# Splitting the edge features in PSUM: raw transposes, a subtraction on TensorE, both parts written by ScalarE

**Profiler page.** One profiled execution on the slowest core, in us unless ns is written; L12 is line 12 of the kernel. 1 busy time (PEld: TensorE's weight loads), 2 busy tenths in 40 slices (PEclk: granted clock), 3 DMA queues, 4 the chain that ended last, 5 costly groups with the idle time before them and its releaser, 6 DMA issues.

```text
span 590.6 us, 7069 instructions
## 1 busy us (share of the span) xinstructions
PE 516.7 (87%) x2545; PEld 421.2 (71%) x2545; DVE 452.4 (77%) x687; ACT 370.4 (63%) x382; POOL 199.3 (34%) x157
## 2 busy tenths in 40 slices
PE   4775697789999999999999999999996769999995
PEld 2543586677887787778778778778784557888884
DVE  7987726299878978888887887897885587677575
ACT  1624426298887987987888798798755622543340
POOL 2317537633534733753653563400033010000001
PEclk9988598797999999999999999999998869999998
DMA  8911045622323422422422432303201944665300
GB/s 245 268 26 36 1 140 181 178 61 82 103 75 108 124 71 89 142 71 72 141 82 82 120 106 71 108 0 125 107 1 57 324 121 149 194 212 176 110 32 37
DMA packets 38509, 65.40 MB, mean 111 GB/s; under 512 B 11156, under 2 KB 19608, under 8 KB 38488
## 3 DMA queue, kind: packets, MB, share of 16 engines
q1 hardware_dynamic: 28888, 33.66, 18.3%
q0 software_dynamic: 9600, 31.46, 17.9%
HBM read 63.54 MB, written 1.57 MB: 110 GB/s over the span
## 4 chain that ended last, share of the span: by engine, by line
PE 33%; DVE 25%; ACT 24%; issue 13%; POOL 2%; DMA 2%; DVEq 0%; ACTq 0%; SPq 0%
PE pg L1031 7%; DVE pre L1290 6%; ACT t L575 5%; ACT t L577 5%; PE pc L876 4%; ACT t L573 4%; PE pb L1007 4%; ACT h_hi L584 4%; PE pa L1007 4%; DVE t L1259 3%; DVE m_lo L1281 3%; ACT m_hi L591 2%; ACT t L553 2%; PE pg L888 2%; POOL edge_rows L442 2%
## 5 line engine op out<-in xcount | busy, mean ns | idle before, releaser
L442 POOL DMA_INDIRECT edge_rows<-xs_rows,idx_rows x60 | 78.9, 1314 | 134.3 <-PE pa L854 107.5
L876 PE MATMUL pc<-w_hi,h_hi 128*128 128x512 f32 x232 | 93.4, 403 | 3.0 <-DVE pre L1290 3.0
L876 PE MATMUL pc<-w_lo,h_hi 128*128 128x512 f32 x232 | 91.6, 395 | 0.0
L876 PE MATMUL pc<-w_hi,h_lo 128*128 128x512 f32 x232 | 91.6, 395 | 0.0
L442 POOL DMA_INDIRECT edge_rows<-xd_rows,idx_rows x60 | 75.3, 1256 | 19.4 <-issue 18.0
L575 ACT ACTIVATE t<-t 128x1024 f32<-128x1024 f32 x64 | 67.5, 1055 | 5.6 <-DVE t L1253 4.6
L553 ACT ACTIVATE t<-pre 128x1024 f32<-128x1024 f32 x32 | 33.9, 1060 | 59.1 <-DVE pre L1290 59.1
L577 ACT ACTIVATE t<-t 128x1024 f32<-128x1024 f32 x64 | 67.9, 1061 | 2.0
L888 PE MATMUL pg<-m_hi,ohd 128*128 128x512 f32 x128 | 52.5, 410 | 17.2 <-DVE m_lo L1281 17.2
L1249 DVE TENSOR_SCALAR t<-t 128x1024 f32<-128x1024 f32 x64 | 44.4, 693 | 21.4 <-ACT t L553 20.8
L1259 DVE SCALAR_TENSOR_TENSOR t<-t,pre 128x1024 f32<-128x1024 f32 x32 | 39.2, 1225 | 27.4 <-ACT t L577 27.4
(11 more groups left out here) (295 smaller groups left out, 1171.5 us busy)
## 6 DMA issues: line engine op xcount, KB each, us to landing
fw_raw<-in_L_ffn_W_dram SPq DMA_DIRECT2D x16, 1024.0 KB, 7.3
w_sb<-in_L_gnn_W_dram SPq DMA_DIRECT2D x2, 2048.0 KB, 10.5
ea_raw<-in_edge_attr_dram SPq DMA_DIRECT2D x4, 512.0 KB, 7.7
fb_rows<-in_L_ffn_b_dram SPq DMA_DIRECT2D x8, 256.0 KB, 6.1
w_sb<-in_L_gnn_weight_dram SPq DMA_DIRECT2D x1, 1024.0 KB, 9.0
w_raw<-in_L_gnn_W_dram SPq DMA_DIRECT2D x1, 1024.0 KB, 7.8
w_sb<-in_L_gnn_W_dram SPq DMA_DIRECT2D x1, 1024.0 KB, 11.4
edge_rows<-xs_rows,idx_rows POOLq DMA_INDIRECT x60, 3.8
```

The source lines that it names most:

```text
L442: pool.indirect_dma_start(edge_rows[:, s % 2, which, t, :], None, (xs_rows, xd_rows)[which][:, :], bass.IndirectOffsetOnAxis(idx_rows[:, w ...
L876: last = pe.matmul(dest[:, j, :], a[:, parity, k, at], b[:, k, :], start=n == 0, stop=n == 3 * DC - 1)
```

**Starting point.**

- median of 3 runs: 591.65 us (591.41 to 592.51)
- the profiled execution's own time: 592.59 us
- its span: 590.6 us
- busy: TensorE, VectorE, ScalarE, GpSimd: 87%, 77%, 63%, 34% of the span
- counting matmuls end, the counts are copied: 41.1 us
- convolution ends: 49.7 us
- first z operation starts: 62.7 us
- z times w1 starts: 71.4 us
- ScalarE's last copy of xd, before its store: 82.8 us
- last operand of the second gathered edge step lands: 106.9 us
- granted TensorE clock, mean of 57 to 69 us: 0.50

**Task.**

```python
x = x + gcn(layernorm(x), adjacency(src, dst), weight, bias)      # adjacency counted from the edges
x = x + bit_ffn(layernorm(x))
z = layernorm(x)
edge_feat = concat([z[src], z[dst], edge_attr])                   # 8192 x (512 + 512 + 64)
messages  = mish(mish(edge_feat @ W1 + b1) @ W2 + b2)
agg       = segment_sum(messages, dst)
u         = mish(concat([z, agg]) @ W3 + b3)
x = x + layernorm(z + u @ W4 + b4) * gamma + beta
x = x + moe_ffn(layernorm(x))                                     # 64 experts, top 2
```

**Modification.** TensorE transposes the raw edge features, 512 pairs of edges at a time (two blocks of edges side by side in one group), twice, into two PSUM banks. ScalarE writes the first bank to `eaT`'s upper half, rounded. A matmul of that with a negated identity then adds minus the high part to the second bank, and ScalarE writes what is left to the lower half. The load of a raw chunk is in four pieces instead of one. GpSimd makes the negated identities, no longer any part of the edge features; its subtractions for `w1` and `w1c` come at other places, and the one for `w2` is VectorE's.

```diff
 gpsimd
+            for half in range(2):
+                pool.affine_select(out=minus_raw[:, half, :], in_=zeros_pp[:, :], compare_op=ALU.not_equal, fill=-1.0,
+                                   base=half * EA, pattern=[[-1, P]], channel_multiplier=1).then_inc(minus_made, 1)
...
-            ea_low(0)
-            ea_low(1)
+            inverse_root(deg[:, :], deg_ready, 1, dinv[:, :], dinv_ready)
+            w1_low(0)
             pool.wait_ge(w_hi_ready, 1)
             pool.tensor_tensor(w1c_lo[:, :], w1c_raw[:, :], w1c_hi[:, :].bitcast(F32), ALU.subtract).then_inc(w_lo_ready, 1)
-            w1_low(0)
-            inverse_root(deg[:, :], deg_ready, 1, dinv[:, :], dinv_ready)
-            ea_low(2)
-            ea_low(3)
+            inverse_root(var_eps[:, 1, :], var_ready, 2, rstd[:, 1, :], rstd_ready)
+            inverse_root(var_eps[:, 2, :], var_ready, 3, rstd[:, 2, :], rstd_ready)
+            pool.wait_ge(z_ready, NC)
             w1_low(1)
-            inverse_root(var_eps[:, 1, :], var_ready, 2, rstd[:, 1, :], rstd_ready)
-            for e in range(4, NT // AT - 1):
-                ea_low(e)
-            inverse_root(var_eps[:, 2, :], var_ready, 3, rstd[:, 2, :], rstd_ready)
-            ea_low(NT // AT - 1)
-            pool.wait_ge(w_hi_ready, 2)
-            pool.tensor_tensor(w2_lo[:, :, :], w2_raw[:, :, :], w2_hi[:, :, :].bitcast(F32), ALU.subtract).then_inc(w_lo_ready, 1)
 scalar
+            def ea_high(g):
+                act.wait_ge(eaT_ps, g + 1)
+                for half in range(2):
+                    act.activation(eaT[0:EA, bass.ts(2 * g + half, 4 * P)], ea_bank(g, 0)[half * EA:half * EA + EA, :],
+                                   ACT.Copy).then_inc(ea_hi_ready, 1)
+
+            def ea_low(g):
+                act.wait_ge(ea_lo_ps, g + 1)
+                for half in range(2):
+                    act.activation(eaT[EA:P, bass.ts(2 * g + half, 4 * P)], ea_bank(g, 1)[half * EA:half * EA + EA, :],
+                                   ACT.Copy).then_inc(eaT_ready, 1)
...
-            ea_out(2)
-            ea_high(4)
-            ea_out(3)
-            ea_high(5)
+            ea_high(3)
+            for g in (3, 4, 5):
+                ea_high(g + 1)
+                ea_low(g)
 
             act.wait_ge(x2_coefs, 1)
...
-            ea_out(4)
-            ea_high(6)
-            ea_out(5)
             ea_high(7)
-            ea_out(6)
+            ea_low(6)
+            ea_low(7)
 tensor
+            def ea_transposes(g, part, stop):
+                for j in range(4):
+                    last = pe.matmul(ea_bank(g, part)[:, j * P:(j + 1) * P], ea_raw[:, g // 2 % 2, g % 2, j].rearrange("p h a -> p (h a)"),
+                                     ident[:, :], start=j == 0, stop=stop and j == 3, is_transpose=True)
+                return last
...
+            def ea_low_part(g):
...
+                ea_transposes(g, 1, False)
+                for half in range(2):
+
+                    pe.wait_ge(ea_hi_ready, 2 * g + half + 1)
+                    last = pe.matmul(ea_bank(g, 1), minus_eye[0:EA, half, :], eaT[0:EA, bass.ts(2 * g + half, 4 * P)],
+                                     start=False, stop=half == 1)
+                last.then_inc(ea_lo_ps, 1)
...
-            for e in range(2, NT // AT - 1):
-                ea_transposes(e)
+            for g in (4, 5, 6, 7):
+                ea_raw_part(g)
+                ea_low_part(g - 1)
+            ea_low_part(7)
...
-            ea_transposes(NT // AT - 1)
 vector
-            onehot_pair(1)
+            onehots_of(2, 0)
 
             dve.wait_ge(rstd_ready, 1)
             dve.scalar_tensor_tensor(out=xn_shift[:, :], in0=moments[:, 0, :, 0], scalar=-1.0, in1=rstd[:, 0, :],
                                      op0=ALU.mult, op1=ALU.mult).then_inc(xn_coefs, 1)
+            onehots_of(3, 1)
...
                 dve.tensor_tensor(xd_lo[:, c, :], pg[:, c, :], xd_hi[:, c, :].bitcast(F32), ALU.subtract).then_inc(xw_lo, 1)
+                if c == 0:
+                    dve.wait_ge(w_hi_ready, 2)
+                    dve.tensor_tensor(w2_lo[:, :, :], w2_raw[:, :, :], w2_hi[:, :, :].bitcast(F32), ALU.subtract).then_inc(w_lo_ready, 1)
```

More of the change, by code:

```diff
@@ L150, in gnn_ffn_stack @@
         oh_d = nc.alloc_sbuf_tensor_at("oh_d", [P, 2, CT, N], BF16, offset=rows_at + 2 * CT * N * 2)
-        ea_hl = nc.alloc_sbuf_tensor_at("ea_hl", [P, 2, AT, 2, EA], F32R, offset=ohd_at)
+        minus_eye = nc.alloc_sbuf_tensor_at("minus_eye", [P, 2, P], F32R, offset=ohd_at)
+        minus_raw = nc.alloc_sbuf_tensor_at("minus_raw", [P, 2, P], F32, offset=ohd_at + 2 * P * 4)
         xs_hi = nc.alloc_sbuf_tensor_at("xs_hi", [P, NC, D], F32R, offset=over + DC * SE * 4)
@@ L156, in gnn_ffn_stack @@
         w2_raw = nc.alloc_sbuf_tensor_at("w2_raw", [P, DC, D], F32, offset=rows_at + 3 * DC * D * 4)
-        ea_raw = nc.alloc_sbuf_tensor_at("ea_raw", [P, 2, 2 * AT, EA], F32, offset=xs_at)
+        ea_raw = nc.alloc_sbuf_tensor_at("ea_raw", [P, 2, 2, AT // 2, 2, EA], F32, offset=xs_at)
         cursor[0] = shared
@@ L236, in l1_banks, with ea_bank @@
             return ((pa, pb), (pg, pa))[s][half] if isinstance(s, int) and s < 2 else l1_ps[half]
+        ea_groups = E // (AT * P)
+        def ea_bank(g, part):
+            return (pg if g in (4, 6) else pb)[:, part, :]
         def l2_banks(s, half, final):
@@ L258, in gnn_ffn_stack @@
         pool_link, act_link = map(sem, ("pool_link", "act_link"))
+        minus_made, minus_ready = sem("minus_made"), sem("minus_ready")
         counts_ready, countsT_ps, adj_ready, deg_ready, dinv_ready, var_ready, rstd_ready = map(sem, (
@@ L267, in gnn_ffn_stack @@
             "conv_ps", "z_ready", "zT_ps", "zT_ready", "xw_ps"))
-        ea_hi_ready, ea_lo_ready, eaT_ps, eaT_ready, w_hi_ready, w_lo_ready, xd_ready = map(sem, (
-            "ea_hi_ready", "ea_lo_ready", "eaT_ps", "eaT_ready", "w_hi_ready", "w_lo_ready", "xd_ready"))
+        ea_hi_ready, ea_lo_ps, eaT_ps, eaT_ready, w_hi_ready, w_lo_ready, xd_ready = map(sem, (
+            "ea_hi_ready", "ea_lo_ps", "eaT_ps", "eaT_ready", "w_hi_ready", "w_lo_ready", "xd_ready"))
         idx_rows_ready, xs_stored, xd_stored, ohd_ready, agg_done = map(sem, (
@@ L301, in _ @@
             sp.dma_start(xin[:, :, :], by_node(x)).then_inc(ld_x, 16)
-            ea_tiles = edge_attr.rearrange("(t p) a -> p t a", p=P)
+            ea_tiles = edge_attr.rearrange("(g h j p) a -> p g h j a", p=P, h=2, j=AT // 2)
             def load_ea(c):
                 if c >= 2:
-                    sp.wait_ge(ea_lo_ready, 2 * c - 2)
-                sp.dma_start(ea_raw[:, c % 2], ea_tiles[:, 2 * AT * c:2 * AT * (c + 1), :]).then_inc(ld_ea[c % 2], 16)
+                    sp.wait_ge(ea_lo_ps, 2 * (c - 1))
+                for g in range(2):
+                    for h in range(2):
+                        sp.dma_start(ea_raw[:, c % 2, g, :, h, :], ea_tiles[:, 2 * c + g, h]).then_inc(ld_ea[c % 2], 16)
             load_ea(0)
@@ L407, in _ @@
             inverse_root(var_eps[:, 0, :], var_ready, 1, rstd[:, 0, :], rstd_ready)
[L410 to L413, removed]
             def w1_low(g):
@@ L448, in _ @@
             pool.wait_ge(counted, NT // CT)
-            pool.wait_ge(w_lo_ready, 2)
+            pool.wait_ge(w_lo_ready, 1)
             pool.wait_ge(xs_stored, 16 * NC)
             gather(1, 0)
+            pool.wait_ge(w_lo_ready, 2)
             pool.wait_ge(xd_stored, 16 * NC)
@@ L471, in _ @@
             act.preload_act_table_set("natural_log_exp_and_others")
[L474 to L485, removed]
+            act.wait_ge(minus_made, 2)
+            act.activation(minus_eye[:, :, :], minus_raw[:, :, :], ACT.Copy).then_inc(minus_ready, 1)
+            def ea_high(g):
[8 more added lines that the diff above has]
+                                   ACT.Copy).then_inc(eaT_ready, 1)
             ea_high(0)
-            ea_high(1)
-            ea_out(0)
-            ea_out(1)
+            ea_low(0)
             act.wait_ge(ld_w1c, 32)
@@ L500, in _ @@
             act.activation(xnT[:, :, :], pg.rearrange("p b (k n) -> p (b k) n", n=N), ACT.Copy).then_inc(xnT_ready, 1)
+            ea_high(1)
+            ea_low(1)
+            ea_high(2)
             act.wait_ge(ld_w1, 16)
@@ L503, in _ @@
                 act.activation(w1_hi[:, g], w1_sb[:, g], ACT.Copy).then_inc(w1_hi_ready, 1)
-            ea_high(2)
-            ea_high(3)
             act.wait_ge(ld_w2, 16)
@@ L510, in _ @@
             act.activation(w2_hi[:, :, :], w2_raw[:, :, :], ACT.Copy).then_inc(w_hi_ready, 1)
+            ea_low(2)
             act.wait_ge(dinv_ready, 1)
@@ L537, in _ @@
                 act.activation(zT[:, :, c * P:(c + 1) * P], pc[:, c, :].rearrange("p (k n) -> p k n", n=P), ACT.Copy).then_inc(zT_ready, 1)
-            ea_out(7)
-            act.wait_ge(ea_lo_ready, NT // AT)
+            act.wait_ge(ea_lo_ps, ea_groups)
             for c in range(NC):
@@ L731, in _, with ea_raw_part @@
             last.then_inc(idxT_ps, 1)
```

(33 more changed lines are left out.)

**Outcome.** The edit hardly moved the run time (-0.4%).

| | before | after |
|---|---|---|
| median | 591.84 us (590.21 to 594.09, 16 runs) | 589.87 us (586.33 to 592.29, 16 runs) |
| ratio | | 0.996, 95% interval 0.9944 to 0.9975 |
| the profiled execution's own time, its span | 592.59, 590.6 us | 588.75, 586.7 us |
| counts copied at | 41.10 us | 35.66 us |
| y_hi (ScalarE) begins | 45.94 us | 43.73 us |

The kernel is about 2 us faster, not 12. The table is read from top to bottom: 5.4 us are gained by the end of the counting, 2.2 are left at y_hi, 0.9 at x1; z begins 2.3 us later than before; its own gain makes that a lead of 3.1 us, 1.1 are left when xs is written and 0.8 when the gathered rows have landed.

A forecast was written before the change was run, and what follows sets the result against it. TensorE was to limit the counting near 35 us instead of 41.1; gains of 5.7 (counting), 5.3 (z) and 1 us (transposes) sum to 12, the serial chain behind shifting whole: 579.6 us, range 575.0 to 585.0.

The forecast's parts named there:

- VectorE's tensor_scalars stand still while GpSimd subtracts: Set-up before the edge loop: one-hot took 4.64 us beside GpSimd's 4.57 us subtraction, two z operations 6.12 beside 4.69.
- The counting ends near 35 us, 5.7 us earlier: Counting matmuls in the set-up: one-hots lose about 7.4 us of standstill; TensorE then limits near 35 us instead of 41.1.
- These 5.7 us enter the sum whole: Set-up: the 5.7 us gained by the end of the counting count in full towards the 12 us.
- The y operation's 2 us are spent behind ScalarE's evictions and a late load, and no more than these: Set-up before z: y gives 2 us more, spent because x2 waits behind ScalarE's evictions, the last after a late load.
- z's 5.3 us, and 1 us from the batch of transposes no longer in between: z falls to about 0.8 us, 5.3 gained; no 1.7 us transposes between z's transposes and w1 product, about 1 gained.
- What is gained before the store of xd moves the rest whole: Behind the set-up: store of xd, gathers, first layer shift whole; w2's low part, about 2.5 us, fits inside the 3.6 us store.

**Why the prediction was wrong in size.**

The prediction was a gain of 12 us (579.6 us, range 575 to 585). The direction and the source of the gain were right; the kernel gained 2 us, 591.84 to 589.87 us, ratio 0.996 (0.9944 to 0.9975). In its profile only 0.8 us of that is set-up: the last rows gathered for the second edge step landed at 106.1 us instead of 106.9. **The main cause: ScalarE, by the order in which the change puts its work, and a load that the change releases late spend on the way what VectorE and TensorE had gained.** With both taken away (ScalarE rounds w1 and w2 first, and the load has a place of its own), and nothing else changed, the same kernel took 581.89 us against 592.62 of the kernel before beside it: 10.7 us by the medians, 10.2 by the ratio of 0.9828. Of these, 8.5 us were gained by the landing of those rows (98.4 instead of 106.9 us).

- *VectorE's tensor_scalars stand still while GpSimd subtracts.* Right. With w2's subtraction alone moved from GpSimd to VectorE in the kernel before, the two z operations fell from 6.12 to 1.93 us and the time to 589.76 us (ratio 0.9939); in the kernel after they take 1.00 us. The Trainium skill, page "SBUF — State Buffer", section "Who interferes with whom", has the rule: a tensor_scalar in a mode with two ports and a GpSimd instruction exclude each other for the whole length of the one that came first. The traces agree: in the kernel before, a one-hot of 0.28 us took 4.64 beside 4.57 us of GpSimd.
- *The counting ends near 35 us, 5.7 us earlier.* Right, within 0.3 us: the copy of the counts went from 41.10 to 35.66 us, 5.4 us.
- *These 5.7 us enter the sum whole.* This is the step that failed first. Behind the counts stands y_hi, ScalarE's, the factor of the convolution; what it needs was ready at 40.8 us, but ScalarE's order puts 7.5 us of roundings of w1 and w2 behind an eviction that waits for TensorE's seventh counting chunk. They ran at 35.0 to 42.5 us, so y_hi began at 43.73 instead of 45.94 us: 2.2 us gained. TensorE idled 4.17 us before the convolution; in the rows the granted clock was then 0.60 for 46 to 50 us, where it had been 1.00 before behind a wait of 1.62 us, and the eight matmuls took 3.4 us instead of 2.1. That left 0.9 us. With the weights rounded first x1 began at 44.35 us, 5.3 us earlier than before, and the kernel took 584.4 us (ratio 0.9856).
- *The y operation's 2 us are spent behind ScalarE's evictions and a late load, and no more than these.* Mis-sized: 5.1 us were spent. From the start of x1, the convolution's result, to the start of z went 13.1 us before and 16.3 after, though y was 1.9 us shorter. y did fall from 2.52 to 0.64 us, but the load of the fourth chunk of raw edge features, released only by the low part of group 3 at 50.5 us (a matmul that stands behind the convolution on TensorE) and issued in four pieces, landed at 55.8 us. x2, ScalarE's step that z needs, began at 60.08 us instead of 56.42, and z at 65.05 instead of 62.73. With a place of its own for that chunk the kernel took 586.25 us (ratio 0.9884). With this and the weights first z began at 57.14 us, 12.8 us after x1, so the charge of 2 us is about right without the late load; the prediction's terms put it at 62.73 less 5.7, or 57.0.
- *z's 5.3 us, and 1 us from the batch of transposes no longer in between.* Nearly: from the start of z to the start of its product with w1 went 8.65 us before and 3.22 us after, 5.4 us less, where the two terms together were 6.3.
- *What is gained before the store of xd moves the rest whole.* Nearly. The 24 matmuls of the first half of the product of z with w1 took 7.8 us after, at a granted clock of 0.50 for their first half, and 5.8 us before: 2.0 us lost, and as much in the kernel with both edits. A gather on GpSimd beside the w2 subtraction on VectorE took 2.46 us instead of 0.95, and by that the gathers of xd's rows lost 0.4 us of the lead, in both kernels. In the kernel with both edits the product began 11.0 us earlier than before, the gathered rows landed 8.5 us earlier, and the kernel ended 10.7 us earlier.

The prediction counted no gain of its own behind the landing of the gathered rows, and there the kernels with the change gained 1.2 to 2.9 us by their medians, and about 3 us by their profiles: from the landing to the end of the span the kernel after took 480.6 us, and 480.8 to 481.0 in its three variants (the load's own place, the weights first, both), against 483.7 in the kernel before and 485.2 in the one with only w2's subtraction moved. In the kernel before, the granted clock fell to 0.50 behind a wait of TensorE of 3.0 us in the edge loop, and in the kernel after it stayed at 1.00 behind the same wait. So more than half of the measured 2 us of the change came from a place that the prediction did not name, and the set-up gave only 0.8. Why the clock fell in one and not in the other stays open: no run here isolates it.

**What to carry to other kernels.**

A gain on one engine counts only as far as the next engine's program order lets it through: before adding it to a sum, walk down every in-order queue behind it, with the new waits in it, to the next instruction that the chain needs. Here work that was not needed yet (7.5 us of weight roundings) had been put behind a wait for a late event, and a double-buffered load had been tied to the last reader of its buffer. When an instruction on a small engine stalls a large one, moving that single instruction is worth trying first: it gave as much as the whole rebuilding.

**What was not expected of the hardware.**

- VectorE's subtraction of w2 (two inputs and an output in SBUF) delays GpSimd's gathers. VectorE's and GpSimd's timelines of the kernel after:

```profile
80.74 2.28 DVE L1274 TENSOR_TENSOR w_lo<-w_raw,w_hi 128x2048 fp32r<-128x2048 f32 x1
```

```profile
79.90 1.17 POOL L441 DMA_INDIRECT edge_rows<-xs_rows,idx_rows  x1 [9.23 <-DMA xs_rows<-xs]
81.38 2.46 POOL L441 DMA_INDIRECT edge_rows<-xs_rows,idx_rows  x1 [0.30 <-issue]
84.14 0.95 POOL L441 DMA_INDIRECT edge_rows<-xs_rows,idx_rows  x1 [0.30 <-issue]
```

  The second gather ends 0.82 us after VectorE's instruction; in the four other kernels with this subtraction on VectorE it took 2.44 to 2.46 us and ended 0.81 to 0.83 us behind it. In the kernel before, with the subtraction on GpSimd, it took 0.95 us. The Trainium skill, page "SBUF — State Buffer", section "Who interferes with whom", says that a tensor_tensor with both inputs in SBUF contends with GpSimd's reads, and infers that it spares the making of descriptors. For this gather, whose indices are in SBUF, the measurement decides: it is not spared. Whether the gather waits with the reading of its indices or with the making of its descriptors, no run here tells apart.

- The clock of the matmuls around z was low in every kernel. TensorE's granted clock of the kernel after, by stretches (length, busy us and instructions of TensorE, its weight loads, VectorE, ScalarE and GpSimd, then the clock, DMA share, GB/s):

```profile
58.00:62.00 4.00, 4.00 (x13) 2.37 (x13) 0.00 (x0) 3.15 (x7) 0.00 (x0) 0.50 0.00 0
62.00:66.00 4.00, 2.53 (x8) 1.43 (x8) 2.88 (x8) 3.65 (x7) 0.70 (x1) 0.50 0.00 0
66.00:70.00 4.00, 3.35 (x12) 2.70 (x11) 2.46 (x4) 2.18 (x4) 3.87 (x1) 0.50 0.00 0
70.00:74.00 4.00, 4.00 (x12) 3.12 (x12) 2.52 (x5) 0.10 (x1) 0.68 (x1) 0.62 0.00 0
74.00:78.00 4.00, 4.00 (x19) 3.29 (x18) 1.93 (x4) 1.26 (x2) 0.00 (x0) 1.00 0.22 81
```

  0.50 is the lower of the clock's two levels, 1.2 GHz. TensorE had idled for 3.6 us before 55.8 us, and was then at the lower level, waits in between, until 73 us. A matmul of 512 columns starts every 0.43 us there and every 0.23 us at the higher level.
